# A wait of TensorE behind the turn of the probabilities, and setup loads in another order on two queues

**Profiler page.** How to read it: one execution, slowest core, us unless ns; L and a number is a source line. 1 busy time by engine, 2 the same in 40 slices (tenths; PEclk the granted TensorE clock), 3 DMA queues, 4 the chain that set the end, 5 groups by cost and what they waited for, 6 DMA issues and landing times.

```text
span 2007.6 us, 53196 instructions
## 1 busy us (share of the span) xinstructions
PE 1696.0 (84%) x15277; PEld 1307.1 (65%) x15277; DVE 1422.8 (71%) x4591; ACT 1165.6 (58%) x3374; POOL 1014.8 (51%) x1504
## 2 busy tenths in 40 slices
PE   3976999980028887689999999999999999999996
PEld 2875888870017776566766777776767776677763
DVE  2787888866891112678888888888888888888762
ACT  2866888860003332346666666666676666666754
POOL 3222333330004443526667776676766677666564
PEclk9997999985558998589999999999999999999999
DMA  5000000000005463111011111011110011110000
GB/s 184 14 20 16 21 22 25 22 23 11 11 13 68 91 81 54 34 21 23 19 20 24 24 24 23 17 23 24 24 24 20 19 24 24 24 21 18 13 5 7
DMA packets 91187, 58.81 MB, mean 29 GB/s; under 512 B 16768, under 2 KB 82688, under 8 KB 91136
## 3 DMA queue, kind: packets, MB, share of 16 engines
q1 hardware_dynamic: 84480, 44.57, 7.6%
q0 software_dynamic: 6656, 13.64, 6.7%
HBM read 44.28 MB, written 13.89 MB: 29 GB/s over the span
## 4 chain that ended last, share of the span: by engine, by line
PE 52%; DVE 16%; ACT 13%; issue 7%; DVEq 4%; DMA 3%; POOL 2%; SPq 1%; ACTq 0%; POOLq 0%
PE psP L1605 13%; PE psO L1447 11%; ACT arena L1339 9%; PE psR L1439 7%; DVE xsT L1095 4%; PE psS L1567 3%; PE psS L1679 3%; PE psS L1431 2%; ACT pT L1236 2%; DVEq L1198 2%; DVE arena L937 2%; PE psR L1577 2%; DMA rows_in<-h_rows,token 2%; PE psO L1577 2%; PE psP L1500 1%
## 5 line engine op out<-in xcount | busy, mean ns | idle before, releaser
L1605 PE MATMUL psP<-w,xsT 128*128 128x384 f16 x3072 | 542.0, 327 | 2.3 <-DVE aoT L1217 1.1
L1605 PEld LDWEIGHTS psP<-w,xsT 128*128 128x128 f16 x3072 | 298.1, 98 | 187.2 <-issue 2.1
L713 POOL TENSOR_TENSOR arena<-arena 128x512 f32<-128x512 f32 x192 | 339.4, 1768 | 35.4 <-POOL arena L713 20.8
L1339 ACT ACTIVATE arena<-psS,rwz 128x128 f32<-128x128 f32 x1024 | 278.8, 402 | 70.3 <-PE psS L1679 64.3
L1447 PE MATMUL psO<-vx,pT 128*64 128x18 f32 x4096 | 241.6, 215 | 1.2 <-ACT pT L1236 1.2
L1447 PEld LDWEIGHTS psO<-vx,pT 128*64 128x64 f32 x4096 | 228.7, 141 | 5.1 <-issue 1.5
L1236 ACT COPY pT<-psR 128x512 f32<-128x512 f32 x256 | 151.8, 593 | 137.2 <-PE psR L1439 136.8
L659 POOL DMA_INDIRECT rows_in<-h_rows,token x80 | 75.7, 946 | 242.2 <-DVE token L1054 144.3
L1439 PE MATMUL psR<-ident,es 128*128 128x128 f32 x1024 | 170.8, 291 | 32.2 <-DVE aoT L1217 17.5
L777 DVE TENSOR_REDUCE mx<-psS 128x16 f32<-128x1024 f32 x128 | 156.8, 1225 | 35.0 <-issue 15.5
L1679 PE MATMUL psS<-wo,aoT 128*128 128x512 f16 x768 | 178.5, 383 | 0.9 <-DVE aoT L1217 0.9
(11 more groups left out here) (300 smaller groups left out, 3277.9 us busy)
## 6 DMA issues: line engine op xcount, KB each, us to landing
ctok<-in_ctx_dram SPq DMA_DIRECT2D x128, 64.0 KB, 1.8
vdup<-in_ctx_dram SPq DMA_DIRECT2D x128, 64.0 KB, 3.0
expert_rows<-rows_out SPq DMA_DIRECT2D x40, 128.0 KB, 1.9
h_rows<-hres SPq DMA_DIRECT2D x32, 128.0 KB, 1.8
arena<-in_L_ffn_W_dram SPq DMA_DIRECT2D x16, 256.0 KB, 4.1
out_dram<-result SPq DMA_DIRECT2D x64, 64.0 KB, 2.3
fetched<-expert_rows,fetch_row POOLq DMA_INDIRECT x128, 3.6
rows_in<-h_rows,token POOLq DMA_INDIRECT x80, 4.1
```

The costliest lines, as they stand in the source:

```text
L713: pool.tensor_tensor(z[:, 0:4, :], z[:, 0:4, :], z[:, 4 * c:4 * c + 4, :], ALU.add).then_inc(z_half, 1)
L1339: w = act.activation(z[:, e, :], psS[:, c, (e % 4) * DM:(e % 4 + 1) * DM], ACT.Copy, scale=rwz[:, off % 2, e:e + 1])
L1605: w = pe.matmul(psP[:, 0:3 * DM], xsT[:, buffer, x_part, e, :], w16[:, w_part, e, :], start=(e == 0 and part == 0), stop=(e == E1 - 1 and ...
```

**Old kernel.**

| | before |
|---|---|
| median of 3 runs | 2006.01 us (2003.73 to 2009.76) |
| the profiled execution: time, span | 2009.47 us, 2007.6 us |
| TensorE busy, share of the span | 1696.0 us, 84% |
| VectorE, ScalarE, GpSimd busy | 1422.8, 1165.6, 1014.8 us |
| granted TensorE clock, mean | 0.924 |
| chain that ended last | PE 52%, DVE 16%, ACT 13%, issue 7%, DVEq 4%, DMA 3% |
| TensorE busy from 800 to 1950 us | 1100.9 of 1150 us |

**Computes.**

```python
x = x + tanh(g_xattn[0]) * L0_xattn(layernorm(x), ctx, ctx, Wq, bq, Wk, bk, Wv, bv, Wo, bo)  # 16 heads of 8
x = x + tanh(g_ffn[0])   * L0_ffn(layernorm(x), Wr, br, W1, b1, W2, b2, gamma, beta, mask)   # top 2 of 8, cap 1280
x = x + tanh(g_xattn[1]) * L1_xattn(layernorm(x), ctx, ctx)      # 16 heads, band |i - j| <= 4
x = x + tanh(g_ffn[1])   * L1_ffn(x, sim_matrix, gates, q_proj, k_proj, v_proj, o_proj)

# L1_ffn, per token t with weights rw[t, e] over 16 experts:
q = einsum('btc,ech,bte->bth', x, q_proj, rw)        # k and v alike
scores = where(causal, q @ k.T / sqrt(128), -inf)
ao = softmax(scores) @ v
out = einsum('bth,ehc,bte->btc', ao, o_proj, rw)
```

**Patch.** In the later layers, the wait of TensorE for ao's low half moves from ahead of the first turn of the probabilities to behind it. In setup, SyncE issues the first four tiles of x first and then every second small load; ScalarE's queue issues the others. The weights of the last layer come in 13 pieces (q, k and v by four experts, 256 KB each, and o_proj whole), two behind each of six context tiles from the third on and one behind the next, where they were four loads ahead of those tiles. The count that VectorE waits for follows.

```diff
             for s in LOOPED:
                 sp.sem_inc(s, C)
-            for dst, src in LOADS:
+            sp.dma_start(xres[:, 0:4, :], x_d[:, 0:4, :]).then_inc(x_in, 16)
+            for dst, src in LOADS[0::2]:
                 sp.dma_start(dst, src).then_inc(loads, 16)
-            sp.dma_start(xres[:, 0:4, :], x_d[:, 0:4, :]).then_inc(x_in, 16)
...
             sp.wait_ge(x_in, 16)
             sp.dma_start(xres[:, 4:T, :], x_d[:, 4:T, :]).then_inc(x_in, 16)
-            for e3, w in enumerate((q_proj, k_proj, v_proj)):
-                sp.dma_start(wqkv[:, :, e3, :], w.rearrange("e c h -> c e h")).then_inc(w32_in, 16)
-            sp.dma_start(wo32, o_proj.rearrange("e h c -> h e c")).then_inc(w32_in, 16)
...
             LATE = 4
-            for k in range(LATE):
-                for j in range(2):
-                    load_ctx(None, 2 * k + 2 + j)
+            PIECES = [(wqkv[:, e:e + 4, t, :], w.rearrange("e c h -> c e h")[:, e:e + 4])
+                      for e in range(0, E1, 4) for t, w in enumerate((q_proj, k_proj, v_proj))]
+            PIECES.append((wo32, o_proj.rearrange("e h c -> h e c")))
+            for i in range(2 * LATE):
+                load_ctx(None, i + 2)
+                for dst, src in PIECES[2 * i:2 * i + 2]:
+                    sp.dma_start(dst, src).then_inc(w32_in, 16)
...
-                dve.wait_ge(w32_in, 64)
+                dve.wait_ge(w32_in, 208)
...
         @block.scalar
         def _(act):
+            for dst, src in LOADS[1::2]:
+                act.dma_start(dst, src).then_inc(loads, 16)
             act.wait_ge(loads, 16 * len(LOADS))
...
-                after(pe, ao_lo, upto(m - 1, T))
                 if has(0):
                     turn_probs(T + n, off % 2, 0)
 
+                after(pe, ao_lo, upto(m - 1, T))
                 after(pe, kT_w, upto(T + n + 2, 2 * T))
```

**After the run.** The kernel now needs 0.98% less time.

| | before | after |
|---|---|---|
| median of 4 runs each | 2006.43 us | 1986.17 us (1983.9 to 1991.43) |
| ratio of the times, 95% interval | | 0.9902 (0.9877 to 0.9927) |
| span of the profiled execution | 2007.6 us | 1989.5 us |
| first output product of stage one (wo_sb and oT) | 56.5 us | 44.4 us |
| first turned tile of the later layers' context | 792.5 us | 780.5 us |

The kernel is faster by some 20 us in the medians and by 18.1 us in the two profiled executions. Of these 18.1 us, 11.3 are there when the first tile of the output is written, and 6.7 come in the 63 steps after it (1084.1 us become 1077.4).

What follows compares the result with a forecast made beforehand. It took the wait ending last in each place as the bound: loads in setup, aoT's low half, then GpSimd's loop, later. 3.0 + 5.5 + 13 = 21.5 us, from 2006 to about 1985 us, range 1976 to 1996.

Steps and rivals of the forecast that it cites:

- Setup, the start: VectorE and ScalarE wait for the last small load; with two queues GpSimd's constants become the bound, about 3.0 us less.
- Setup, the third context tile: TensorE's 5.86 us wait for ctok's third tile behind four 1 MB weight loads: about 5.5 us less.
- 8.5: Setup's two terms together: 3.0 us from the earlier start and 5.5 us from the third ctok tile.
- What starts earlier stays earlier: After setup: no engine is full at that time, so the time gained there is kept.
- The way to the other side: Wait returns before the next transposes, 256 KB pieces delay early ctok 1 to 2 us in eight steps: 2014 us; slower 0.03.
- The later layers: Transposes fill TensorE's wait for aoT's low half; 0.22 us a step over 60 steps, 13 us, not 17.5.
- the two loops: Later layers: TensorE's wait for aoT's low half, and the nearly as long GpSimd loop, crossing two steps, gaining 0.44 us once.

**Why the prediction came out near the time, and where its terms missed.**

The prediction was 1985 us, and 1986.17 us were measured. The sum was closer than its terms: setup brought more than it said, the later layers about half.

**The main cause** is that TensorE starts earlier and that two of its waits are gone. At the first output product of stage one the changed kernel is 12.0 us ahead (44.43 us in place of 56.46): 3.2 us from the earlier start, 5.9 from the wait for the third context tile, and 3.0 that go with TensorE's clock: its matmuls came to their short times a group earlier. Of these 12.0 us 11.3 are left at the first result (909.43 us in place of 920.69). From the first to the last result the later layers gain 6.7 us (1084.1 become 1077.4), from the wait for ao's low half (17.5 us of TensorE's time before, none at that place after). With the moved wait alone the later layers took 1077.45 us; with only the weights put behind the context tiles, or only the small loads on two queues, they took 1084.25 and 1084.12: the two parts are independent.

**Setup, the start: right.** It said that half of the small loads on another queue would let GpSimd's constants become the bound, 3.0 us earlier. VectorE starts at 15.88 us in place of 19.06, released by GpSimd. On this the Trainium skill, page "DMA: Bandwidth & Descriptors", section "Issuing engines are not separate DMA queues", says that issuing from several engines saves only the time to issue, which is usually small beside the transfers. The traces agree with the first half: each small load but a queue's first keeps its queue for 0.42 to 0.49 us, and the issue of the last of them ended at 12.16 us in place of 14.93. Here that time is on the path, because the loads are small and an engine waits for all sixteen.

**Setup, the third context tile: right, with the size near.** It said 5.5 us of TensorE's 5.86 us wait would go, since the tile stood in the queue behind 4 MB of weights. With only the weights moved behind it the wait was gone, and the third score products came at 43.72 us, 6.0 us earlier than in a run with the old setup and the clock up in time. The Trainium skill, page "DMA: Bandwidth & Descriptors", section "Queues, rings and completion order", has each DMA engine take the descriptors of a ring in order; the trace agrees, in that TensorE got a 64 KB tile issued at 38.50 us behind 4 MB only at 45.05, where the median tile lands in 1.8 us.

What was not seen is that the two parts of setup overlap. With the small loads on two queues alone the wait for that tile also fell, from 5.86 to 3.04 us, because x and the weights left earlier. Read at the third group of score products and against a run with the old setup whose matmuls had their short times there (49.74 us), the two queues alone give 5.6 us, the order alone 6.0, and both 8.9 (40.80), so 8.5 was well sized. The 3 us more that the profile of before shows go with the clock: its 16 score products still took 1.24 us at 51.30 us, where every profile with a changed setup had 0.73 by its third group. The prediction has no term for it, and that the changed setup makes the clock rise earlier is not shown: with the old setup one profile of three had 0.73 there too.

**What starts earlier stays earlier: nearly.** The lead of 12.0 us stood for sixteen tiles, fell to 8.6 where all engines wait for the splitting of the weights, and was 10.6 us at the end of stage one. The granted clock was at its lower level, 1.2 GHz, for 41 us there and for 31 in the profile of before. The five profiles with 38 or 41 us all lost 3.0 to 3.6 us at that place against before, and the other one with 31 lost none; that the longer fall is the reason was not tried.

**The way to the other side** did not come. It had the 256 KB pieces of the weights make the early context tiles late; after the change no wait for a context tile is on TensorE's list from 15 to 430 us. It had the wait for ao's low half come back before the next transposes; a single one, of 0.4 us, is listed there.

**The later layers: the two loops were named rightly, the size was not.** It said that the transposes fill the wait, and that the loop through GpSimd would then hold the steps: 0.22 us a step over 60 steps, 13 us. The wait is filled, and ScalarE's wait for zsum went from 3.2 to 47.1 us. A second z buffer, with which ScalarE need not wait for GpSimd's sum of the tile before, shows the order of the two loops in the regular steps: in the kernel before it does not shorten them (35.59 us for two steps, 35.54 without it), in the changed kernel it cuts two steps from 35.22 to 35.02.

But two steps lost 0.33 us and not 0.44. The starts of TensorE's instructions over twenty regular steps show where it went. At the first turn of the probabilities TensorE saves 0.79 us in two steps, more than the prediction counted. Of that, 0.10 comes back at the transposes behind the turn, where the wait now stands, and 0.35 at the first score products of the next step, which need VectorE to be through with the tile before them in PSUM (xsT from psS). In one step of two they now start 0.53 us behind ao's products, where the kernel before, shown first, has 0.22:

```profile
1516.34 0.38 PE L1699 MATMUL psT<-prT,qkv 128*128 128x128 f32 x2
1516.56 0.60 PE L1627 MATMUL psS<-band,ident_bf 128*128 128x256 bf16 x4
```
```profile
1476.80 2.18 ACT L1343 ACTIVATE arena<-psS,rwz 128x128 f32<-128x128 f32 x8 [1.03 <-POOL zsum L721]
...
1481.76 2.48 DVE L1097 SCALAR_TENSOR_TENSOR xsT<-psS,xsT 128x512 f16<-128x512 f32 x4 [0.23 <-ACT xsT L1332]
1484.05 0.38 PE L1703 MATMUL psT<-prT,qkv 128*128 128x128 f32 x2
1484.58 0.61 PE L1631 MATMUL psS<-band,ident_bf 128*128 128x256 bf16 x4
```

VectorE ends at 1484.24 us, and in the steps of this kind the score products start 0.33 us after it. VectorE waited for ScalarE's xsT, and ScalarE, before it, for zsum (1.03 us): with the second z buffer 0.19 of the 0.35 us go. The prediction followed the loop through GpSimd to ScalarE, but not on through VectorE to TensorE.

Over all 63 steps from the first result to the last, 44 steps of the regular lengths give 7.1 us and the others 1.2, less 1.5 us that one early step takes longer. There TensorE's clock fell: in all three profiles with the moved wait the second group of output products took 4.3 or 4.5 us, and in the four without it 2.8.

```profile
909.39 4.29 PE L1683 MATMUL psS<-wo,aoT 128*128 128x512 f16 x12
...
1493.36 2.76 PE L1683 MATMUL psS<-wo,aoT 128*128 128x512 f16 x12
```

Both rows are of the kernel after, the same twelve products in that early step and in a regular one; from 906.9 to 910.3 us the granted clock was 0.82 on average, and 0.70 from there to 914.0, between stretches at 1.00; the record has it at the lower level for 3.4 us from 909.1. It goes with the moved wait over the seven profiles, but why the clock falls there was not tried.

**The range** was wide enough. That 8.5 + 13 came so near to 11.3 + 6.7 is partly luck: the first is short by 2.8 us, the second long by 6.3, and the medians differ by 2 us more than the profiles.

**What stays open.** Why the clock rises earlier in some executions, and why it falls at the early step once the wait has moved, was not tried. With the second z buffer two steps gained 0.52 us in all; the rest of the 0.79 still comes back at the same two places (0.10 and 0.16), and what else would have to move there was not tried.

**What to carry to other kernels.**

A wait belongs directly in front of the first instruction that needs it; what an in-order engine can do without it goes ahead, and fills it. Before the gain is counted, follow the second-longest loop through the same step back to the engine that waited: here the wait gave 0.79 us in two steps, and 0.33 were left of it. Where a small load that an engine will need soon stands in a queue behind megabytes that are needed much later, turn the order round. Two fixes of the same wait don't add up: here 5.6 and 6.0 us alone made 8.9 together.

**What the runs showed of the hardware.**

- The moment at which TensorE's clock rises differs between executions of the same setup: the third group of score products took 1.24 us in two profiles of the old setup and 0.73 us in a third, and the first record of the granted clock, at 1.00, begins at 55.9, 56.9 and 47.9 us. It moves the first output product by 3 us.
- Where all engines wait for the splitting of the weights the granted clock falls to its lower level, 1.2 GHz, for 31 us in two profiles, 38 in one and 41 in four, and the five profiles with the longer falls lost 3.0 to 3.6 us there against the kernel before, which had 31.
- A load's issue can hold its queue for long: the first 1 MB load of weights kept SyncE's queue for 9.1 us, right behind the issue of 3.9 MB of x, the later ones for 2.3 us each, and a piece of 256 KB for 0.4 to 0.5 us.
